# A loop over eight tiles in place of four in the expert stage of a transformer block

## The edit

Each loop of the expert stage goes over eight tiles a pass (`PASS`), five times, where it went over four. TensorE now has its first four tiles written out in front of the loop, as VectorE, GpSimd and (for its loads) SyncE had already. The order of the operations on each engine is the same. The body of `tiles` is TensorE's old loop body.

```diff
         U = 4
         LOOPED = NT // U * U - 2 * U
         assert LOOPED + 2 <= PAIR0
+        PASS = 2 * U
+        PASSES = (LOOPED - U) // PASS
+        assert U + PASS * PASSES == LOOPED
...
-                with sp.Fori(0, LOOPED // U - 1) as i:
-                    for j in range(U):
+                with sp.Fori(0, PASSES) as i:
+                    for j in range(PASS):
                         sp.wait_ge(xg_free, 1)
                         sp.sem_inc(xg_free, -1)
-                        load(j, U * (i + 1) + j)
+                        load(j % U, PASS * i + U + j)
...
-                with pool.Fori(1, LOOPED // U) as i:
-                    for j in range(U):
+                with pool.Fori(0, PASSES) as i:
+                    for j in range(PASS):
                         weigh((j + 2) % U)
-                        send(j, U * i + j)
+                        send(j % U, PASS * i + U + j)
...
-                with pe.Fori(0, LOOPED // U) as i:
-                    e = expert(U * i)
-                    for j in range(U):
-                        after = expert(U * i + j + 1)
+                def tiles(n, many):
+
+                    e = expert(n)
+                    for j in range(many):
+                        after = expert(n + j + 1)
                         up(j + 1, after, False)
                         turn(j + 2)
                         down(None, j % 2, (e, e))
                         e = after
+
+                tiles(0, U)
+                with pe.Fori(0, PASSES) as i:
+                    tiles(PASS * i + U, PASS)
...
-                with dve.Fori(1, LOOPED // U) as i:
-                    for j in range(U):
+                with dve.Fori(0, PASSES) as i:
+                    for j in range(PASS):
                         split(1 - j % 2)
-                        take_x(j + 2, U * i + j + 2)
-                        take_y(j, U * i + j, False)
+                        take_x(j + 2, PASS * i + U + j + 2)
+                        take_y(j, PASS * i + U + j, False)
```

## The program it belongs to

```python
gate_logits = xf @ Wg + bg
top_w, top_i = jax.lax.top_k(gate_logits, 2)
top_w = jax.nn.softmax(top_w, axis=-1)
w_dense = jnp.sum(jax.nn.one_hot(top_i, E) * top_w[..., None], axis=1)
for e in range(E):                                   # E = 8 experts
    h = jax.nn.gelu(xf @ W1[e] + b1[e], approximate=False)   # 256 -> 1024
    out = out + w_dense[:, e:e + 1] * (h @ W2[e] + b2[e])    # 1024 -> 256
```

## Where the time went without the edit

| | |
|---|---|
| median of 3 runs | 1257.96 us |
| profiled execution | 1257.13 us (span of the core 1255.3 us) |
| TensorE busy, matmuls | 1104.0 us (88%) |
| TensorE busy, weight loads | 965.2 us (77%) |
| VectorE busy | 757.9 us (60%) |
| ScalarE busy | 746.1 us (59%) |
| GpSimd busy | 729.8 us (58%) |
| mean granted TensorE clock | 0.943 |

### One profiled run, no edit

The page is one execution under the profiler, slowest core; times in us unless marked ns, Lnnn a source line. Parts: engine busy times, 40 slices in busy tenths (PEclk is TensorE's granted clock), DMA queues, the critical chain, the costliest instruction groups (busy, mean ns, idle before and its releaser), DMA issues. The chain is left out here.

```text
span 1255.3 us, 37881 instructions
## 1 busy us (share of the span) xinstructions
PE 1104.0 (88%) x12025; PEld 965.2 (77%) x12026; DVE 757.9 (60%) x2692; ACT 746.1 (59%) x1771; POOL 729.8 (58%) x839
## 2 busy tenths in 40 slices
PE   4898878999999878886259999999999999999995
PEld 2666678999999866665248888888888888888784
DVE  7887878998899846657434444444444444444341
ACT  3566678898889845454145555555555555555661
POOL 6324346666666615666516666666666666666556
PEclk9999989999999988777569999999999999999998
DMA  7979888878779469886522333323333233233212
GB/s 176 258 233 284 249 214 202 200 194 199 191 196 213 136 226 332 256 273 205 195 59 46 53 48 49 50 48 48 51 52 51 44 49 50 48 52 53 28 23 31
DMA packets 150571, 168.43 MB, mean 134 GB/s; under 512 B 15695, under 2 KB 141695, under 8 KB 150087
## 3 DMA queue, kind: packets, MB, share of 16 engines
q1 hardware_dynamic: 109270, 123.59, 35.1%
q0 software_dynamic: 21984, 31.18, 14.4%
q10 hardware_dynamic: 19232, 12.64, 4.6%
HBM read 107.52 MB, written 64.70 MB: 137 GB/s over the span
## 5 line engine op out<-in xcount | busy, mean ns | idle before, releaser
L1725 ACT ACTIVATE e_g_hi<-e_ps_h,keep_b 128x256 f16<-128x256 f32 x392 | 202.3, 516 | 238.4 <-PE e_ps_h L1623 238.3
L1791 DVE TENSOR_TENSOR e_g_lo<-e_gf,e_g_hi 128x256 f16<-128x256 f32 x424 | 184.4, 435 | 166.9 <-ACT e_gf L1725 130.6
L1637 PE MATMUL e_ps_y<-w2s,e_g_hi 128*128 x1664 | 276.9, 272 | 0.0
L1623 PE MATMUL e_ps_h<-e_xt,w1s 128*128 128x256 f16 x2352 | 270.1, 275 | 5.6 <-PEq L1615 4.8
L1623 PEld LDWEIGHTS e_ps_h<-e_xt,w1s 128*128 x2352 | 224.0, 98 | 45.7 <-issue 11.2
L977 POOL TENSOR_TENSOR b_p<-b_s,b_p 128x392 f16<-128x392 f32 x196 | 178.8, 933 | 97.5 <-DVE b_p L864 88.8
L1543 POOL DMA_INDIRECT out<-e_y,e_token x106 | 180.3, 1701 | 88.1 <-POOLq L1556 44.4
L1637 PE MATMUL e_ps_y<-w2s,e_g_lo 128*128 x832 | 226.7, 272 | 0.0
L1725 ACT ACTIVATE e_gf<-e_ps_h,keep_b 128x256 f32<-128x256 f32 x392 | 204.7, 522 | 0.0
L1637 PEld LDWEIGHTS e_ps_y<-w2s,e_g_hi 128*128 128x128 f16 x1664 | 160.3, 98 | 18.2
L923 ACT ACTIVATE b_s<-b_s,b_neg_max 128x196 f32<-128x196 f32 x392 | 158.7, 458 | 0.1
(11 more groups left out here) (182 smaller groups left out, 1727.2 us busy)
## 6 DMA issues: line engine op xcount, KB each, us to landing
h_v<-v_rows SPq DMA_DIRECT2D x196, 99.5 KB
e_xg<-slots SPq DMA_DIRECT2D x49, 273.0 KB, 2.8
a_w_in<-in_w SPq DMA_DIRECT2D x16, 512.0 KB, 4.5
c_w_in<-in_w SPq DMA_DIRECT2D x16, 512.0 KB
v_rows<-h_v_sb SPq DMA_DIRECT2D x14, 455.0 KB, 7.1
a_x<-in_x SPq DMA_DIRECT2D x14, 448.0 KB, 6.3
qk_hi<-h_o_hi SPq DMA_DIRECT2D x14, 448.0 KB, 5.5
qk_lo<-h_o_lo SPq DMA_DIRECT2D x14, 448.0 KB, 6.9
```

The costliest lines, as they stand in the source:

```text
L1623: mm = pe.matmul(ps_h[:, hc % 4, 0:ST], w1s[:, bass.ds(e, 1), w, a:a + 128].rearrange("p a n -> p (a n)"), xt[:, s, :, 2 * p + k, :], star ...
L1637: mm = pe.matmul(result(m == NT - 1, s, h), g[:, s, hc, h * 128:(h + 1) * 128], w2s[:, bass.ds(experts[h], 1), w, a:a + C].rearrange("p a ...
L1725: last = act.activation(dst, ps_h[:, hc % 4, 0:ST], ACT.Gelu, bias=b1_sb[:, bass.ds(e * HC + hc, 1)], scale=1.0 / WSCALE)
L1791: dve.tensor_tensor(g_lo[:, s, hc, :], gf[:, hc % 4, :], g_hi[:, s, hc, :], ALU.subtract).then_inc(gs_ok, 1)
```

## Timing with the edit

The kernel now needs 1.8% more time.

The kernel with eight tiles a pass takes 1279.64 us (median of 8 runs, 1277.48 to 1283.76); the kernel before, in runs beside it, 1258.45 us. The ratio of the means is 1.0175, with a 95% interval of 1.0159 to 1.0191: slower by about 21 us. The profiled execution took 1276.9 us with a span of 1275.1 us, against 1257.13 us and 1255.3 us before.

What follows compares the result with a forecast made beforehand. The prediction took TensorE to bound the expert stage; six saved jumps at 0.30 us gave 1257.96 - 1.8 = 1256.2 us, a gain of 0.14%, with a range of 1254.0 to 1267.0 us.

Steps and rivals of the forecast that it cites:

- TensorE sets the pace: Expert stage: one tile's up-products begin 10.95 us after the last one's, with no idle shown but 0.15 us at the loop's edge.
- jumps of the other engines are worth nothing: Expert stage: the other engines' loops lose jumps too, but they wait for TensorE, so no gain was counted.
- a jump costs TensorE 0.30 us and six saved ones bring 1.8 us: TensorE's expert loop: 10 jumps back become 4; six at 0.30 us save 1.8 us, all on TensorE's path.
- the doubled body most likely stays: TensorE's loop body of eight tiles, about eight code blocks, stays on chip; the trace shows residence only up to six.
- the other case: Doubled body doesn't stay; four jumps back wait at most 2.9 us each, 11.6 us lost, 1267.8 us; chance about 0.4.

## Afterwards

### Why the prediction was wrong

The cause of the slowdown is code fetched anew in TensorE's loop. With eight tiles the body of 2110 instructions doesn't stay on the chip, queue q8 brings it again in every pass (39 packets between 740 and 1100 us, none before), and TensorE stands 3.3 to 3.8 us at each of the four jumps back until a packet lands. With TensorE alone put back to four tiles, and eight kept on the other engines, the kernel took 1257.83 us against 1258.11 us before, a ratio of 1.0003 (0.9986 to 1.0021): the whole loss goes.

Point by point:

- **That TensorE sets the pace, and that jumps of the other engines are worth nothing: right.** The run just told keeps the longer passes of VectorE, GpSimd and SyncE and gains nothing measurable by them.
- **That a jump costs TensorE 0.30 us and six saved ones bring 1.8 us: the 0.30 us right for a body that stays, the 1.8 us not seen.** The four jumps that remained cost far more than the ten of before: the steps from tile to tile there were 16.0 to 17.4 us in place of 10.95 us, 22.2 us over in all, against about 10 x 0.30 = 3.0 us before. The difference, 19.2 us, is nearly the 19.8 us between the profiled executions (1276.9 and 1257.13 us). In a kernel of eight tiles a pass with products left out until its body had 1526 instructions, a jump cost 0.2 to 0.6 us; no kernel here has eight whole tiles in a body that stays.
- **That the doubled body most likely stays: wrong, and this is the step that failed.** The trace of before showed that six packets of code stay in the attention loop and that four tiles take four packets; so eight tiles take about eight, which no loop had shown to stay. The prediction said so, gave this case 0.4, and still put its time where the body stays. Measured in loops of four tiles with empty instructions added, 1514 instructions stay and 2106 don't; in loops of eight tiles, some with products left out, 1526 stay and 1726, 2014 and 2110 don't. With eight tiles and 1526 instructions q8 brought 46 packets, against 82 with 1726, and no stand of 3 us was left at the jumps.
- **The price of the other case, at most 2.9 us a jump and 1267.8 us: too low.** A jump cost 5.0 to 6.5 us. The stand itself was 3.3 to 3.8 us, more than the longest wait for issue of before, which was used as a bound though it was a wait of another kind: it ends at 650.08 us, ahead of the second tile, 0.3 us behind VectorE's copy of the rows that this tile multiplies (649.11 to 649.80 us). And a second term was missing: after the stand the granted clock was at its lower level of 1.2 GHz for 3.0 to 5.6 us, and the next 48 products took 6.9 to 8.1 us in place of 5.41, 7.5 us over four jumps. The upper end of the range, 1267.0 us, lay below even this price, and so 12.6 us below the time of 1279.64 us.

The Trainium skill (Runtime: NRT & Kernel Launch, "Instruction fetch mechanics") says that a taken branch whose target lies outside the window of fetched code, of two pages, forces a fetch before work goes on; the stands at the jumps, and their absence inside the passes, agree with the fetch. They don't agree with the two pages: the 1526 instructions, some six packets of 16.4 KB, jumped back without a fetch, and the measurement decides. The Trainium skill (Advanced Engine Details and Errata, "ISA Cache") gives TensorE 128 KB; by an estimate at the page's 16 KB for 256 instructions, 1726 instructions are 110 KB. They did not stay, so for the body of a loop the measurement decides here too.

The limit in these runs lies between 1526 and 1726 instructions.

### What to carry to other kernels

Before a loop on TensorE is unrolled further, count the instructions of its body, weight loads and register instructions among them, and look at the instruction queue of the trace: here 1526 stayed and 1726 did not. A jump back to code that stays cost 0.3 us in the kernel before, one to code that must be fetched 4.5 to 6.5 us; with eight whole tiles that is half as much again as the stand, since the clock drops behind it. So a loop is best unrolled within the limit. Code without a loop may do as well, for the straight code of four tiles in front cost nothing measurable, but a kernel without the loop was not run. An unproved condition that carries the whole outcome should move the forecast, and its price needs every term that follows from a stand.

### What was not expected of the hardware

An empty instruction between TensorE's products isn't free: 115 of them in a tile made it 16.4 us in place of 10.95 us, 47 ns each, at a granted clock of 0.97 to 1.00. With 263 a tile took 27.7 us, 64 ns each, at a granted clock of 0.77 to 0.83.

Just past the limit the fetching is not partial: a pass of 1726 instructions brought 9 packets, and one of 2110 brought 10 (82 and 88 in the whole kernel). At the 255 to 260 instructions a packet of the code that runs on without a jump, the 1726 lie in at most eight packets, so code behind the loop's end is fetched as well; that it takes room from the body, and so puts the limit below 2048 instructions, is a guess that no run tests. Between 1526 and 1726 instructions no run was made, and how the place of the loop in the code moves the limit was not tried.
